# GpSimd's subtractions for the low parts of weights, cut to 512 columns each

**Profile.** The page is one execution under the profiler, slowest core; times in us unless marked ns, Lnnn a source line. Parts: engine busy times, 40 slices in busy tenths (PEclk is TensorE's granted clock), DMA queues, the critical chain, the costliest instruction groups (busy, mean ns, idle before and its releaser), DMA issues.

```text
span 1374.5 us, 23707 instructions
## 1 busy us (share of the span) xinstructions
PE 1307.8 (95%) x7988; PEld 1036.3 (75%) x7988; DVE 928.0 (68%) x2182; ACT 724.2 (53%) x1305; POOL 733.1 (53%) x636
## 2 busy tenths in 40 slices
PE   8999998999998999999989999999988999999994
PEld 7887876888887788888777777777766977676772
DVE  5888757556656755556677878787776586666661
ACT  4454445433443544433227777777775324777772
POOL 4567676555458454555437655446553113655662
PEclk9999999999999999999999999999999999999997
DMA  6000011111221111111220000000011914555553
GB/s 230 1 1 1 16 32 62 46 47 46 68 71 46 46 46 47 46 46 46 99 86 4 18 21 21 21 21 2 6 47 63 391 54 161 97 105 104 98 100 44
DMA packets 30152, 86.21 MB, mean 63 GB/s; under 512 B 2960, under 2 KB 7824, under 8 KB 28624
## 3 DMA queue, kind: packets, MB, share of 16 engines
q1 hardware_dynamic: 19856, 59.51, 12.2%
q0 software_dynamic: 10176, 25.17, 9.3%
HBM read 65.54 MB, written 19.14 MB: 62 GB/s over the span
## 4 chain that ended last, share of the span: by engine, by line
PE 77%; DVE 6%; POOL 5%; ACT 4%; issue 4%; DMA 1%; POOLq 0%; DVEq 0%; ACTq 0%
PE ps L965 12%; PE ps L967 12%; PE ps L966 12%; PE ps L1082 7%; PE ps L1083 7%; PE ps L1084 7%; PE ps L1238 5%; PE ps L1419 5%; PE ps L1230 2%; DVE den L1903 2%; ACT sc L1733 2%; PE ps L1262 2%; PE ps L1330 2%; PE ps L1256 1%; POOL w_up L763 1%
## 5 line engine op out<-in xcount | busy, mean ns | idle before, releaser
L763 POOL TENSOR_TENSOR w_up<-w_up_raw,w_up 128x768 fp32r<-128x768 f32 (+1 forms) x60 | 127.0, 2152 | 103.0 <-ACT w_up L1564 103.0
L2078 DVE TENSOR_TENSOR acc<-ps,acc 128x512 f32<-128x512 f32 x128 | 87.6, 686 | 119.6 <-PE ps L967 119.6
L2208 DVE CUSTOM_DVE_ANT_0 sc<-ps,msk 128x256 f32<-128x256 f32 (+1 forms) x512 | 146.3, 353 | 28.0 <-PE ps L1230 15.2
L1721 ACT COPY pt<-ps 128x512 f32<-128x512 f32 x192 | 111.4, 580 | 77.4 <-PE ps L1238 77.4
L939 POOL DMA_INDIRECT out<-yx,ids x39 | 75.0, 1924 | 84.5 <-DMA out<-yx,ids 59.6
L1238 PEld LDWEIGHTS ps<-ident,sc 128*128 128x128 f32 x768 | 83.6, 140 | 44.9 <-issue 24.0
L1733 ACT ACTIVATE sc<-sc,mxs 128x256 f32<-128x256 f32 x256 | 116.8, 508 | 1.3 <-DVE mxs L2208 0.9
L857 POOL TENSOR_TENSOR sc<-mxs,sc 128x512 f32<-128x512 f32 x64 | 64.6, 1040 | 93.3 <-DVE mxs L2208 93.3
L965 PE MATMUL ps<-w_dn,m_s 128*128 128x512 f32 x256 | 102.2, 399 | 12.1 <-DVE acc L2078 11.7
L1238 PE MATMUL ps<-ident,sc 128*128 128x128 f32 x768 | 109.7, 279 | 3.6 <-ACT pt L1721 3.6
L1082 PE MATMUL ps<-yt,w_up 128*128 128x512 f32 x256 | 100.6, 393 | 0.7 <-issue 0.7
(11 more groups left out here) (334 smaller groups left out, 3749.0 us busy)
## 6 DMA issues: line engine op xcount, KB each, us to landing
rawx<-weights SPq DMA_DIRECT2D x8, 1536.0 KB, 13.1
w_up_raw<-weights SPq DMA_DIRECT2D x15, 768.0 KB, 4.4
w_dn_raw<-weights SPq DMA_DIRECT2D x16, 512.0 KB, 5.1
wlow<-weights SPq DMA_DIRECT2D x3, 1536.0 KB, 6.6
ctx_raw<-ctx_t SPq DMA_DIRECT2D x8, 512.0 KB, 4.6
h_rows<-hd POOLq DMA_DIRECT2D x16, 256.0 KB, 4.7
out<-acc SPq DMA_DIRECT2D x4, 1024.0 KB, 4.6
w_up_raw<-weights SPq DMA_DIRECT2D x15, 256.0 KB, 4.7
```

The lines of the kernel that those rows point to most:

```text
L763: return nc.gpsimd.tensor_tensor(out=to[:, j, 1, ops, :, :].rearrange("p o k n -> p (o k n)"), in0=raw[:, j, 1, ops, :].rearrange("p o n - ...
L1721: nc.scalar.copy(pt[:, u % PLACES, :], bank).then_inc(turned[k], 1)
L2078: nc.vector.tensor_tensor(acc[:, tile, :], ps[:, BANK_D[t % 2], :], acc[:, tile, :], ALU.add).then_inc(mlp["acc"], 1)
L2208: ins = nc.vector.tensor_tensor_reduce(sc[:, at_, n * w:(n + 1) * w], ps[:, u % 4, n * w:(n + 1) * w], m_in, -0.25, 3e38, ALU.add, ALU.min ...
```

**Timings so far.**

| what | value |
|---|---|
| median of 3 runs | 1372.06 us (1371.5 to 1374.33) |
| profiled execution | 1376.26 us, span 1374.5 us |
| TensorE matmuls (PE) | 1307.8 us busy, 95% |
| VectorE (DVE) | 928.0 us busy, 68% |
| ScalarE (ACT) | 724.2 us busy, 53% |
| GpSimd (POOL) | 733.1 us busy, 53% |
| granted TensorE clock, mean | 0.986 |
| chain that ended last | PE 77%, DVE 6%, POOL 5%, ACT 4%, issue 4%, DMA 1% |

**Computes.**

```python
h = layernorm(x)
q, k, v = split(rms(h) @ w_qkv.T)                 # q and k normalised again
w = exp(k)
y = sigmoid(q) * (cumsum(w * v) / (cumsum(w) + 1e-6))
u, g = split(y @ w_swiglu.T)                      # 2 x 2048 hidden features
x = x + h + (u * silu(g)) @ w_out.T
x = x + Q + softmax_attention(Q, ctx) @ w_o.T + b_o      # Q = layernorm(x)
x = x + xf + experts(xf) + shared(xf)             # xf = layernorm(x)
```

**Change tried.** Three subtractions of GpSimd are cut into pieces of at most 512 columns: the slot of 3072 into six, each group of three or four tiles of 256 columns into two (512 and 256, or 512 and 512), the down weights into two. The semaphore is raised by the last piece, as it was by the whole. Nothing else is touched; the third slot's subtraction, written out in the attention's loop, stays whole.

```diff
+            def cut(n):
+
+                return [slice(i, min(i + D, n)) for i in range(0, n, D)]
+
             def split_slot(p, name):
                 pool.wait_ge(raw_slot[name], 32)
                 own.link(nc.gpsimd.tensor_copy(wsplit[:, p, 0, :], wlow[:, p, 1, :]))
-                nc.gpsimd.tensor_tensor(out=wsplit[:, p, 1, :], in0=wlow[:, p, 1, :], in1=wsplit[:, p, 0, :],
-                                        op=ALU.subtract).then_inc(slot_w, 1)
+                for n in cut(SLOT):
+                    ins = nc.gpsimd.tensor_tensor(out=wsplit[:, p, 1, n], in0=wlow[:, p, 1, n], in1=wsplit[:, p, 0, n], op=ALU.subtract)
+                ins.then_inc(slot_w, 1)
...
             def low_of(v, j, ops, n):
                 pool.wait_ge(mlp["w_hi"], 4 * v + n)
                 to, raw = w_up[v % 2], w_up_raw[v % 2]
-                return nc.gpsimd.tensor_tensor(out=to[:, j, 1, ops, :, :].rearrange("p o k n -> p (o k n)"), in0=raw[:, j, 1, ops, :].rearrange("p o n -> p (o n)"),
-                                               in1=to[:, j, 0, ops, :, :].rearrange("p o k n -> p (o k n)"), op=ALU.subtract)
+                for o in range(ops.start, ops.stop, 2):
+                    two = slice(o, min(o + 2, ops.stop))
+                    ins = nc.gpsimd.tensor_tensor(out=to[:, j, 1, two, :, :].rearrange("p o k n -> p (o k n)"), in0=raw[:, j, 1, two, :].rearrange("p o n -> p (o n)"),
+                                                  in1=to[:, j, 0, two, :, :].rearrange("p o k n -> p (o k n)"), op=ALU.subtract)
+                return ins
...
             def split_dn(v):
                 pool.wait_ge(mlp["dn_hi"], v + 1)
-                nc.gpsimd.tensor_tensor(out=w_dn[v % 2][:, 1, :, :], in0=w_dn_raw[v % 2][:, 1, :, :], in1=w_dn[v % 2][:, 0, :, :], op=ALU.subtract).then_inc(mlp["w_dn"], 1)
+                for j in range(JB):
+                    ins = nc.gpsimd.tensor_tensor(out=w_dn[v % 2][:, 1, j, :], in0=w_dn_raw[v % 2][:, 1, j, :], in1=w_dn[v % 2][:, 0, j, :], op=ALU.subtract)
+                ins.then_inc(mlp["w_dn"], 1)
```

**Effect.** The edit hardly moved the run time (-0.24%).

The changed kernel took 1370.3 us in the median of 18 runs (1368.55 to 1374.82), the kernel before, run beside it again, 1374.23 us in the median of its 18. The ratio is 0.9976 with a 95% interval of 0.9968 to 0.9984: 0.24% faster, or 3.3 us (2.2 to 4.4). The two medians differ by 3.9 us; here and in the experiments the gain is read from the ratio and its interval. All of before's later runs lie above the median of the three known ahead of the forecast (1372.06 us). One of the 18 took 4911.08 us, for a reason that is not known; the others took 1371.5 to 1377.09 us.

The account below looks back on a forecast made before the run. TensorE was taken to bound the kernel, standing still only three times where GpSimd subtracts weights. The terms -2.5 + 0.5 + 0.9 + 0.3 summed to -0.8 us, giving 1371.3 us, range 1367.0 to 1375.0.

Parts of the forecast that it names:

- The step that failed: Sixteen steady MLP turns: GpSimd has room and TensorE is full, so faster VectorE products there bring nothing.
- The MLP's end: VectorE's two products end some 5 us earlier; of TensorE's 5.49 us wait 2 to 3 are kept, 2.5 as estimate.
- The costs at the two waits: TensorE's other two waits, where GpSimd itself is late: cut subtractions before them add +0.5 us and +0.9 us.
- the third cost: Last slot of the attention: cutting it adds 0.9 us to GpSimd, perhaps 0.3 us on the path.
- The strongest way to a slower time: VectorE delays GpSimd's slot: nothing kept at 681 us, other waits grow 2 to 3 us, 1375.0 us; slower by over 0.2% 0.14.
- The rival: Slots-alone forecast, MLP's end: engines slow each other in proportion; products still about 9 us, 0 to +1 us; no chance given.

**Why the prediction was right in its range, and where it was wrong.**

The forecast was 1371.3 us (1367.0 to 1375.0), or -0.8 us, most likely within 0.2%; measured were 1370.3 us and -3.3 us (ratio 0.9976, 0.9968 to 0.9984), just over 0.2% faster. The time lies in the range, and the gain is above the one that was thought most likely by a little (the interval, 0.16% to 0.32%, takes in 0.2%). That the time came within 1.0 us of the forecast is luck: the forecast started from 1372.06 us, the kernel before took 1374.23 us in its later runs, 2.2 us more, and the gain was 2.5 us larger than forecast. One term of the sum was missing, and it is the larger one.

**The main cause of the gain is the cut of the down weights' subtraction.** With that cut alone the kernel took 1370.96 us against 1374.49 us (ratio 0.998, -2.7 us, interval -4.1 to -1.2), at the same mean granted clock, and its regular MLP turns were 29.92 us instead of 30.18, exactly as with the whole change. In each turn VectorE makes two products, one behind the other, each of two tiles that both lie in SBUF, just as GpSimd gets to the low parts of the down weights. VectorE has to wait for the end of the GpSimd instruction under way. In two pieces the second product waits for 512 columns instead of 1024; the pair takes 3.49 us instead of 4.03 (2.92 with that cut alone), and the addition behind it, which frees a bank of PSUM for TensorE, is in time.

**The step that failed:** "in the sixteen steady turns GpSimd has room and TensorE is full, so faster products there bring nothing." TensorE was not quite full. Before the change it began one matmul of every turn 0.37 us after the one ahead instead of 0.23, and the next ones late too, 0.26 us per turn together. The list of waits does not have so short a gap, and its busy share does not show it (each matmul is counted as 0.39 us, though they start every 0.23 us). Over the MLP this makes about 2.8 us (ten regular turns of 0.26 us, and 0.24 us in the turn behind the middle), of which 0.7 us is given back at the wait at 446 us: the turns took 451.62 instead of 453.85 us. The period of a turn, 30.18 us against the 29.92 us that its matmuls need, would have shown it ahead of the result.

**The MLP's end was sized well by its stage, but by another path, and not by the time of the whole.** The forecast was that the two products there would end some 5 us earlier, and that 2.5 of TensorE's 5.49 us would be kept. The products fell from 9.53 to 4.24 us, and the stage from 50.62 to 48.10 us (48.40 in a second profile). I had followed the six pieces to 10.9 us after the start of the slot; they took 9.49, and TensorE waited 0.22 us for them. What kept TensorE instead was VectorE's normalised tiles (2.56 and 0.69 us), and a term that the forecast had nowhere is the granted clock, which read 0.50 there in every profile. With the slots alone cut it did so for about 7 us, as before the change: TensorE waited 3.4 us less in this stage (4.01 instead of 7.44 us), but worked through more of the low stretch, and the stage was 2.15 us shorter. That the 2.5 us came out nearly right is luck: the wait that limits it and the clock were both not in the sum.

With the slots alone cut the whole kernel was only 0.7 us faster (interval -1.9 to +0.4): some 1.5 us are given back somewhere. In that profile 1.23 us go with a fall of the granted clock in the next stage, which a kernel with whole slots had too, and 0.8 us lie ahead of the first turn, where the clock was also low for longer. The runs' mean granted clock was lower wherever the slots were cut: 0.9862 with the slots alone, 0.9847 with them in pieces of 256 columns, 0.9855 with the down weights too, 0.9858 with all three cuts, against 0.9870 to 0.9871 in the kernel before run beside them (the first 18 runs with all three cuts had 0.9867). It was also 0.9860 in the five runs with the up weights alone cut. So a part of what the cut of the slots gains may be lost as clock; that is not shown, and why it should be so is open.

**The costs at the two waits were sized well, the third cost was not there.** The wait of TensorE on GpSimd's up weights at 223 us grew from 4.40 to 4.83 us (forecast +0.5), that at 446 us from 4.30 to 5.39 us (forecast +0.9). The last slot's subtraction, cut, took 7.47 instead of 6.78 us of GpSimd (forecast +0.9), and +0.3 us on the path was forecast for it. The attention up to its last block took 307.95 to 308.11 us in the five profiles with the slot cut and 307.97 to 308.13 in the three with it whole: no cost can be seen.

**The strongest way to a slower time was the wrong one.** It was to be the slot that comes late. The one in this kernel was the cut of the up weights: with that alone the kernel took 1383.15 us, +8.1 us. The pieces delay the whole subtraction of the down weights by about 0.6 us against the products, VectorE's pair takes 4.58 us, and every regular turn is 30.74 us. In the change this is hidden, because the down weights are cut as well. With the up weights left whole and the other two cuts made, the turns took 449.89 us against 451.62 and 452.75 in the two profiles of the change; in time 1371.2 against 1372.24 us on one chip, with overlapping intervals.

That VectorE waits for the end of a whole GpSimd instruction is seen in every size: 7.19 us behind one of 3072 columns, until 688.93 us where that one ends at 688.38 us; 2.88 us behind one of 1024, 1.78 us behind one of 512, 1.23 us behind one of 256. The additions into `acc`, with one operand in PSUM, take 0.67 to 0.69 us in all eight profiles. The rival, that the two engines slow each other in proportion, is ruled out: with the slots cut GpSimd worked longer there (9.50 us instead of 7.03) and VectorE's pair took 4.11 instead of 9.53 us. This is as the Trainium skill has it: SBUF — State Buffer, section "Who interferes with whom", says that a VectorE instruction with two SBUF inputs contends with a GpSimd instruction that reads SBUF, and calls the contention "an exclusive lock". The traces agree: the waiting product ended about half a microsecond after GpSimd's instruction, which is about the product's own time.

**What to carry to other kernels.**

Where VectorE works on two SBUF tiles, cut the GpSimd instruction that it meets, and leave whole those ahead of it: a cut cost 0.14 us here (eight pieces in 8.95 us, four groups in 8.40), and whatever follows the pieces ends that much later. Compare the period of a steady stage with the matmuls it needs (here 30.18 against 29.92 us), since gaps of at most 0.15 us, 0.26 us a turn, stand in no list of waits and brought more here (2.7 us by the runs, 1.2 to 4.1) than the cut aimed at the one wait of 5.49 us that heads it (0.7 us by the runs, -0.4 to 1.9; 2.2 by the stage). Below the size at which the other engine is in time, smaller pieces only move the wait to the engine that is cut: with 256 columns TensorE waited 4.25 us for the slot.

**What the runs showed of the hardware that was not expected.**

- The same GpSimd subtraction of 512 columns is shown as 1.30 us or as 1.7 us: where VectorE got in ahead of it, its row begins with the wait. The two pieces of the down weights take 3.46 us for that reason; without two meetings with VectorE they would be 2.6 by an estimate from the 1.30.
- The granted clock fell or did not fall behind one and the same wait. In all eight profiles TensorE waits 1.7 us for VectorE's maxima in the attention's first block; in four of them the clock then read 0.50 to 0.60 over a stretch of 3 us, so it was at its lower level of 1.2 GHz for most of it, and the stage took 22.76 to 22.81 us; in the other four it stayed at 1.00, with 21.52 to 21.53 us. The windows of the kernel with the slots alone cut show it in the last row (us from:to, length, busy us and instructions of five engines, clock, DMA share, GB/s):

```profile
711.00:721.00 10.00, 8.02 (x73) 7.26 (x71) 5.04 (x34) 0.63 (x1) 1.98 (x2) 1.00 0.26 93
721.00:733.52 12.52, 11.99 (x102) 9.74 (x103) 8.13 (x59) 8.90 (x18) 12.36 (x12) 0.86 0.01 2
```

It happened with the slots cut, with the up weights cut, with slots and down weights cut and in one of the two profiles with all cut, and not in the other. So the whole change does not always bring this 1.2 us; with one profile of most kernels, the traces cannot say whether a cut makes it more frequent.
- A shorter wait does not always spare the low clock. At the MLP's end the clock read 0.50 in all eight profiles, for about 7 us in six of them and about 3.5 us in two (the first profile of the changed kernel, and slots and down weights cut). Behind the wait at 446 us it was about 7 us in four profiles and about 3.5 us in the other four, and there the turn was no longer for it: 41.39 us with the slots alone cut (3.5 us low) and 41.39 us before (7 us low). So what such a fall goes with is 1.2 us at one place and nothing at another. The first pair of profiles, at 7.3 us where the runs differ by 3.3, differs by 2.8 us in its last two stages, with the clock at 0.50 around 1050 us before and at 1.00 after.
